# Token placing of a routed mixture in three VectorE functions, the slot table one shared step later

**Profiler page.** One profiled execution on the slowest core, in us unless ns is written; L12 is line 12 of the kernel. 1 busy time (PEld: TensorE's weight loads), 2 busy tenths in 40 slices (PEclk: granted clock), 3 DMA queues, 4 the chain that ended last, 5 costly groups with the idle time before them and its releaser, 6 DMA issues. The chain is left out here.

```text
span 1254.5 us, 24064 instructions
## 1 busy us (share of the span) xinstructions
PE 1074.2 (86%) x8434; PEld 613.2 (49%) x8434; DVE 857.4 (68%) x1606; ACT 619.8 (49%) x945; POOL 484.6 (39%) x432
## 2 busy tenths in 40 slices
PE   3879999987689997855658989999878999999995
PEld 1513333333223334453435457777746666666664
DVE  6779999917757747687646579999886466544442
ACT  4218888872145564425442468888631244333221
POOL 4169999100481000105540038885003144344432
PEclk9959999995789997987868999999988999999998
DMA  6452111100611100000001525554010255322223
GB/s 203 165 141 72 46 54 45 36 10 27 183 46 43 42 25 1 1 1 1 1 1 52 182 77 156 164 157 122 2 35 18 68 113 113 79 43 40 44 37 59
DMA packets 55873, 84.77 MB, mean 68 GB/s; under 512 B 10257, under 2 KB 37905, under 8 KB 55505
## 3 DMA queue, kind: packets, MB, share of 16 engines
q1 hardware_dynamic: 43280, 54.36, 14.0%
q0 software_dynamic: 12496, 29.10, 10.1%
HBM read 55.40 MB, written 22.71 MB: 62 GB/s over the span
## 5 line engine op out<-in xcount | busy, mean ns | idle before, releaser
L1552 DVE TENSOR_REDUCE part_max<-psum 128x1 f32<-128x512 f32 x256 | 161.0, 684 | 14.7 <-PE psum L1431 11.1
L1526 ACT ACTIVATE probs<-psum,mask_bias 128x1024 f32<-128x1024 f32 x128 | 141.7, 1114 | 37.4 <-PE psum L1440 36.6
L2641 POOL DMA_INDIRECT sums_dram<-weighted_rows,rows_of x39 | 61.8, 1586 | 155.3 <-DVE weighted_rows L2852 151.6
L1141 DVE TENSOR_REDUCE neg_max<-psum 128x1 f32<-128x512 f32 x128 | 84.0, 688 | 34.6 <-PE psum L1033 33.3
L1431 PE MATMUL psum<-k_stacks,q_stacks 49*128 49x512 f16 x256 | 91.3, 417 | 8.7 <-PEq L860 6.5
L1440 PE MATMUL psum<-q_stacks,k_stacks 50*128 50x512 f16 x256 | 91.9, 393 | 1.3 <-ACT probs L1526 1.2
L2777 ACT ACTIVATE hidden_hi<-psum 128x640 f16<-128x640 f32 x47 | 33.1, 704 | 120.4 <-PE psum L2695 120.4
L2839 DVE TENSOR_TENSOR prod<-psum,silu 128x682 f32<-128x682 f32 x47 | 40.8, 869 | 69.1 <-ACT silu L2795 65.9
L189 PE MATMUL psum<-experts,slot_x_hi 128*128 x234 | 83.1, 355 | 2.4 <-issue 2.4
L1792 ACT ACTIVATE xt_hi<-psum 128x512 f16<-128x512 f32 x128 | 70.3, 595 | 29.1 <-PE psum L1754 28.9
L1463 PE MATMUL psum<-probs,v_buf 128*32 128x256 f32 x1024 | 82.3, 394 | 1.0 <-ACT probs L1526 0.6
(11 more groups left out here) (457 smaller groups left out, 2934.3 us busy)
## 6 DMA issues: line engine op xcount, KB each, us to landing
z<-in_moe POOLq DMA_DIRECT2D x18, 512.0 KB, 4.2
z<-in_moe SPq DMA_DIRECT2D x9, 512.0 KB, 3.5
k_scr<-k_t_hi SPq DMA_DIRECT2D x16, 256.0 KB
v_buf<-values SPq DMA_DIRECT2D x16, 256.0 KB, 2.4
k_buf<-k_scr SPq DMA_DIRECT2D x32, 128.0 KB, 3.0
k_scr<-k_t_lo SPq DMA_DIRECT2D x12, 256.0 KB
k_stacks<-k_scr SPq DMA_DIRECT2D x32, 96.0 KB
z<-in_moe POOLq DMA_DIRECT2D x6, 468.0 KB, 3.9
```

What stands on the lines that cost most here:

```text
L1141: dve.tensor_reduce(neg_max[:, r % 2, h, t:t + 1], candidate_bank(v, h), AX.X, ALU.max, negate=True).then_inc(m.maxed.sem, 1)
L1526: act.activation(probs[:, u % 4, :, :], score_banks(u), ACT.Exp, bias=bias, scale=scale).then_inc(m.probs.sem, 1)
L1552: dve.tensor_reduce(part_max[:, r % 2, h, t, c:c + 1], candidate_bank(v, h), AX.X, ALU.max).then_inc(m.maxed.sem, 1)
```

**Old kernel.**

- median of 3 runs: 1260.75 us (1258.15 to 1261.41)
- the profiled execution's own time: 1256.56 us
- its span in the trace: 1254.5 us
- TensorE (PE) busy: 1074.2 us, 86%
- VectorE (DVE) busy: 857.4 us, 68%
- ScalarE (ACT) busy: 619.8 us, 49%
- GpSimd (POOL) busy: 484.6 us, 39%
- mean granted TensorE clock: 0.923
- TensorE busy in 979 to 985 us, a shared step: 6.00 of 6.00 us, clock 1.00
- TensorE busy in 991 to 1053 us: 61.67 of 62.00 us, clock 1.00
- up products of step 1 (PE), last one ends: 940.4 us
- table's last products (PE) begin: 967.19 us
- first transposes of gathered rows (PE): 982.1 us
- gathers, issue to landing: 2.7 / 2.8 / 4.7 us (least / median / most)

**Reference program.**

```python
gate = jnp.einsum('bsd,ed->bse', x, Wg) + routing_bias
_, top_idx = jax.lax.top_k(gate, K)                       # K = 4 of E = 8
mask = jax.nn.one_hot(top_idx, E, dtype=gate.dtype).sum(-2)
probs = jax.nn.softmax(jnp.where(mask > 0, gate, -jnp.inf), axis=-1)
weights = probs * mask
out = _swiglu(x, Ws1, Ws2, Ws3)                           # shared expert
h1 = jnp.einsum('bsd,ehd->ebsh', x, W1)
h2 = jnp.einsum('bsd,ehd->ebsh', x, W2)
eo = jnp.einsum('ebsh,edh->ebsd', jax.nn.sigmoid(h1) * h1 * h2, W3)
out = out + jnp.einsum('ebsd,bse->bsd', eo, weights)
```

**Change tried.**

`place_tokens` is cut in three. The expert part (`place_experts`) stays behind the product of step 0, the token part (`place_tokens`) moves behind the product of step 1, and the description of the slots (`describe_slots`) behind that of step 2. The table's three batches move from steps 2, 3 and 4 to steps 3, 4 and 5; with them `hit_lanes` (one step ahead of the batch on VectorE), `fill_table` and `read_table` move by one step. The operations themselves are the same.

```diff
--- before.py
+++ after.py
@@ -2424,7 +2424,7 @@
     steps = TT + SLOT_TILES
     late = [(e, a, b) for e in LATE for a, b in PIECES]
     late_step = {FIRST_LATE_STEP + i: i for i in range(len(late))}
-    table_step = {2: range(0, 3), 3: range(3, 6), 4: range(6, TT)}
+    table_step = {3: range(0, 3), 4: range(3, 6), 5: range(6, TT)}
     last_table_step = max(table_step)
     late_tile = {TT * (e - TOP): (i + 1) * len(PIECES) for i, e in enumerate(LATE)}
     flat = experts[:, :, :, :].rearrange("p e s n -> p (e s n)")
@@ -2506,7 +2506,7 @@
             step(dve, dve.tensor_tensor(gate, gate, top.unsqueeze(2).to_broadcast([P, TT, EXPERTS]),
                                         ALU.mult))
 
-        def place_tokens(dve):
+        def place_experts(dve):
             step = m.vchain.step
             dve.wait_ge(m.counted.sem, m.counted.at(1))
             step(dve, dve.tensor_scalar(padded_int, counts[:, TT * EXPERTS:], float(P - 1), None, ALU.add))
@@ -2529,6 +2529,8 @@
             dve.tensor_scalar(offsets, past_sum, float(EXPERT_SIZE), None, ALU.mult)\
                .then_inc(m.offsets_made.sem, 1)
 
+        def place_tokens(dve):
+            step = m.vchain.step
             shape = [P, TT, TOP, EXPERTS]
             step(dve, dve.tensor_tensor(is_order, rank.unsqueeze(2).to_broadcast(shape),
                                         routing.orders[:, :].unsqueeze(1).unsqueeze(3).to_broadcast(shape),
@@ -2540,6 +2542,9 @@
             step(dve, dve.tensor_copy(slot_int, slot))
             step(dve, dve.tensor_scalar(slot_int, slot_int, 7, None, ALU.logical_shift_right))
             step(dve, dve.tensor_copy(slot_tile, slot_int))
+
+        def describe_slots(dve):
+            step = m.vchain.step
             shape = [P, TT * TOP, SLOT_TILES]
             step(dve, dve.tensor_tensor(tile_hit.rearrange("p t k n -> p (t k) n"),
                                         routing.tiles[:, :].unsqueeze(1).to_broadcast(shape),
@@ -2865,7 +2870,7 @@
 
                 rank_experts(dve)
                 multiply(0)
-                place_tokens(dve)
+                place_experts(dve)
                 for s in range(1, steps + 2):
                     if s >= 2:
                         scale(s - 2)
@@ -2877,6 +2882,10 @@
                         x_low(slot_tile_of(s + 1))
                     if s < steps:
                         multiply(s)
+                    if s == 1:
+                        place_tokens(dve)
+                    if s == 2:
+                        describe_slots(dve)
                     for t in table_step.get(s + 1, ()):
                         hit_lanes(dve, t)
                     if s in late_step:
```

**After the run.** Run time went down by 0.65%.

With the change the kernel takes 1250.36 us (median of 11 runs, 1246.99 to 1257.28), before it 1259.01 us (11 runs, 1252.27 to 1262.25). The ratio is 0.9935, 95% interval 0.9913 to 0.9956: 8.2 us faster, between 5.5 and 11.0 us (the two medians alone differ by 8.65 us). A second comparison of the same two kernels gave 1247.63 against 1255.94 us, ratio 0.9946 (0.9923 to 0.9969).

What follows compares the result with a forecast made beforehand. The prediction took TensorE to bound the kernel around the change and nearly throughout the later steps. Its terms, 7.5 - 2.1 - 0.3 = 5.1 us faster, gave 1255.6 us, between 1252.0 and 1259.5.

Steps and rivals of the forecast that it cites:

- The step that failed: Later steps: TensorE-bound nearly throughout, so the shared steps' sum of 5.1 us reaches the end.
- The idle and the low clock go: Shared step 1, before and during step 0's down products: 4.7 us idle plus 2.8 us low clock go, 7.5 us.
- The table's last tile and `hidden_low` in step 3: Step 3, after its up products: TensorE waits about 0.8 us for the last table tile, 1.3 us for hidden_low.
- The first gather, now wanted earlier: First gather: issued near 972, landing 976 to 977, wanted by TensorE at 976.7; 0.3 us taken for it.
- the local sum: Shared steps: 7.5 - 2.1 - 0.3 = 5.1 us gained.
- The rest of the kernel only hands the sum on: Later steps, TensorE-bound nearly throughout: the 5.1 us reaches the end, giving 1255.6 us.
- The strongest way to no gain: Step 3's waits drop the clock (2.8 us), first gather lands 2.5 us late: 1261 us; slower 0.06, within 0.3% 0.25.

**Why the prediction had the mechanism right and the time wrong.**

I predicted 1255.6 us, 5.1 us faster, in a range from 1252.0 to 1259.5; the kernel took 1250.36 us and was 8.2 us faster. The direction and the mechanism in the shared steps were right, the size too small, and the measured time lies below the range.

The main cause of the gain: VectorE no longer does all of the token placing ahead of the subtraction that the down products of step 0 wait for. Before, TensorE stood idle for 4.72 us there and then ran at 1.2 GHz to about 951 us; after, it runs through at 2.4 GHz. Measured from the transposes of step 1 to those of step 11, the stretch (the local one below) fell from 70.09 to 64.22 us, 5.87 us, and in a second pair of traces from 70.07 to 64.21. With the table's move alone it stayed at 70.09.

The step that failed is the last one: that the later steps are bound by TensorE nearly throughout, so that the sum of the shared steps reaches the end unchanged. What the runs showed in its place: from step 11 to step 47 the kernel before took 232.24 us with 6.55 us of TensorE idle, and with the change it took 229.47 us with 4.01 us idle, 2.8 us less with no instruction changed there, nearly all of it in waits for gathered rows (4.1 against 1.8 us). In a second pair of traces it was 1.7 us, most of it slower products behind one late gather. The rows that I had gone by ended at 1053 us, and the waits for late gathers came behind it. Whether the change causes the difference or the two executions just differ stays open.

Point by point:

- *The idle and the low clock go, 4.7 + 2.8 = 7.5 us.* Right. Steps 1 and 2 together took 20.38 us and take 11.99, of which 0.65 us is a part of the table that moved on to step 3: 7.7 us. `hidden_low` of step 1 ended at 947.39, 0.48 us ahead of the products that need it (947.87), as forecast. The clock's share was measured by itself: 42 spare products in the wait of the kernel before kept the clock up and shortened it by 2.85 us.
- *The table's last tile and `hidden_low` in step 3 cost 0.8 + 1.3 = 2.1 us.* Close in size, 1.86 us (8.48 against 6.62), but one path was not in the forecast. `hidden_low` ended at 956.27, close to where the forecast put it and 0.06 us ahead of the down products (956.33), and alone would have held them nearly as long. The profile puts the waits (0.24 and 1.00 us, with short batches between them) down to GpSimd's spreading, which let the table's last part go at 955.83. I had priced VectorE's lane tiles beside GpSimd (3.46 us, measured 3.44) but not what they do to GpSimd's own spreads, which took up to 1.42 us each beside them and 0.97 us alone. That the path left out ended only 0.06 us later is luck for the forecast.
- *The first gather, now wanted earlier, costs 0.3 us.* It cost nothing. It was issued at 973.34 us and TensorE used it near 977.9 with no wait.
- *So the local sum is 5.1 us.* It was 5.87 us: the terms mis-sized were 7.5 for 7.7, 2.1 for 1.86 and 0.3 for 0.
- *The rest of the kernel only hands the sum on.* The comparison shows 8.2 us (5.5 to 11.0) the first time and 6.8 us (3.9 to 9.7) the second; 5.87 lies in both intervals. The 0.9 to 2.3 us beyond it, if they are real, lie outside steps 1 to 10. The routed steps took 229.5 and 229.1 us with the change, 232.2 and 230.9 us without. One thing speaks for an effect of the later table. All four comparisons with it gained more than steps 1 to 10 did: the change 2.3 and 0.9 us more, the table moved alone 1.5, the change with token part and slot description in one piece 1.8. The three with the early table lie at -0.9 (that one piece, but the table in its early steps), 0.9 (wait filled with products) and 0.1 us (the kernel before again). Each of these has an interval of some 3 us to either side. Against it, the kernel before differs by 1.4 us between two of its own traces, and one late gather with the clock falling behind it adds 3.8 us in some. What remains beyond 5.9 us stays open.
- *The starting point.* I subtracted from 1260.75 us, a median of three runs. Over eleven runs the same kernel has 1259.01 us. Of the 5.2 us between my time and the measured one, 1.7 is this, 0.8 the local sum, and 2.7 what the medians show beyond the local stretch, the part that is open. With the first two put right the forecast would have been 1253.1 us, inside the range.
- *The strongest way to no gain: the waits of step 3 drop the clock and the first gather lands late.* Neither happened: the clock stayed at 1.00 through step 3.

The three functions are not needed for it. With the token part and the slot description together behind step 1, the local stretch was 64.45 us and the kernel took 1250.52 us, like the change. With that same cut but the table left in its early steps the wait came back one step later (4.0 us, and the low clock behind it), and the kernel took 1256.37 us against 1258.06, no difference that can be told.

**What to carry to other kernels.**

A long run of small operations on one engine costs another engine only where it stands ahead of something that engine waits for; cut it at the last result that is wanted soon, put the remainder behind a product, and move its consumer back by as many steps, or the wait only moves. Price an idle stretch of TensorE with the slow products behind it: here 4.7 us of wait brought 2.85 us more, 60% on top. And when a forecast is a difference of half a per cent, take the starting time from more than three runs, and compare traces by the start times of a repeated instruction: over the ten steps around the change these repeated to 0.02 us where whole runs spread by 10 us.

**What the runs showed of the hardware.**

**The clock does not follow the length of one wait alone.** A wait of 1.46 us for a gather was followed by the low clock (granted clock 0.83 over the step, in the kernel before run again, and after a wait of 1.45 us in the one with the 42 spare products the step was as long), one of 1.93 us for `hidden_low`, with token part and slot description in one piece, was not (0.28 us for a 256-column product right behind it), nor was one of 1.22 us for a gather in the kernel before, nor the change's 1.00 us. The 1.93 us wait made its step 2.10 us longer (8.07 against 5.97), the 1.46 us one made it 3.83 us longer (10.02 against 6.19), of which 2.08 us are slower products (TensorE busy 8.27 against 6.19 us). The Trainium skill's rule in "TensorE: Matmul & The Clock Gate", "What's actually happening", names recent activity as what decides. These rows agree in so far as a wait's own length did not decide it.

**VectorE and GpSimd slow each other.** GpSimd's spreads in the change, then with only the table moved, where they ran with no lane tiles beside them (duration of one in ns, least / median / most, and first and last start):

```profile
L2572 POOL TENSOR_TENSOR spread_kinds<-tile_hit,slot_kinds x8: 968/1416/1417, 951.6 to 960.3; 128x468 f16<-128x468 f16 x8
```

```profile
L2567 POOL TENSOR_TENSOR spread_kinds<-tile_hit,slot_kinds x8: 966/968/972, 949.9 to 956.4; 128x468 f16<-128x468 f16 x8
```

0.97 us alone, 1.42 us beside `hit_lanes`. Without lane tiles the spreads still ran beside `hidden_low`, one of whose inputs lies in PSUM, and neither was slowed:

```profile
949.74 0.82 DVE L2821 TENSOR_TENSOR hidden_lo<-psum,hidden_hi 128x640 f16<-128x640 f32 x1
```

Three lane tiles on VectorE took 3.44 us beside GpSimd in the change, and in the kernel before, after GpSimd had ended:

```profile
955.00 1.88 DVE L2560 TENSOR_TENSOR z<-lanes,slot_lane 128x512 f16<-128x512 f16 x3
```

That is 0.63 us a tile alone and 1.15 beside, as a mean: in the change the first tile took 0.69 us and the other two 1.46 each. "SBUF — State Buffer" in the Trainium skill, section "SBUF: two separate sides", says that the two engines share a pair of ports under an exclusive lock, which a VectorE operation with two SBUF inputs takes against a GpSimd operation that reads SBUF. The traces agree that the two slow each other: spread and lane tile in turn took about 1.38 us a pair (954.45 to 955.83 between two of TensorE's batches). That is 0.2 us under the sum of 0.97 and 0.63 us, so it isn't shown that one shuts the other out for its whole length. This pace set most of the remaining 1.86 us in step 3, by way of the spreads and of `hidden_low` behind the lane tiles alike: an estimate from the same rows puts the third spread, at 0.97 us each, at an end near 954.5 and `hidden_low`, behind three tiles of 1.88 us, near 954.7, where the table's part without waits would have ended at 954.5.
